# A scratch table that holds x beside the node sums, and one wide gather where there were two

## The diff under test

The scratch table gets rows of 1 KB: x in the first half, z in the second. Each fill of zeros writes only the z halves, and beside each of the first 25 fills a DMA copies 2,048 rows of x (the last one 848) from the input into the x halves, from DRAM to DRAM, also on ScalarE's queue. The scatter of z and the loads of the chunks and of the last 80 rows address the z halves. The last part gathers one whole row of 1 KB for each listed node, and VectorE reads both halves from the same tile.

```diff
--- before.py
+++ after.py
@@ -73,6 +73,8 @@
 LB = 10
 LOOK_UNIT, EDGE_UNIT = 6, 13
 SPAN = LR * P
+XRUN = 16
+XPIECES = -(-N // (P * XRUN))
 ZROWS = 16
 NZ = 2 * IT * P * ZROWS
 PADROW = N + 176
@@ -125,7 +127,9 @@
 
     TB = nc.dram_tensor("part_rows", [NSEG + 1, 3 * D], f32).ap()
     TB3 = TB.rearrange("r (f c) -> (r f) c", c=D)
-    ZF = nc.dram_tensor("z_of_nodes", [NZ, D], f32).ap()
+    XZ = nc.dram_tensor("x_and_z_of_nodes", [NZ, 2 * D], f32).ap()
+    XZ2 = XZ.rearrange("r (f c) -> (r f) c", c=D)
+    XZ3 = XZ.rearrange("r (f c) -> r f c", c=D)
 
     SEA = nc.dram_tensor("sorted_features", [T * P, DE], f32).ap()
     SLD = nc.dram_tensor("src_low_rows", [T, P], f16).ap()
@@ -148,7 +152,7 @@
         SX = sb("SX", [P, 6 * 4 * D], f32)
         S = SX[:, 0:BODY * P].rearrange("p (j w) -> p j w", w=P)
         listed = lambda a: SX[:, a * CT:(a + 1) * CT]
-        LZ = ECS_[:, 0:2 * WRING * D].rearrange("p (j w) -> p j w", w=D)
+        LZ = ECS_[:, 0:4 * WRING * D].rearrange("p (j w) -> p j w", w=2 * D)
         US = SX[:, BODY * P:BODY * P + 2 * CW]
         ET = sb("ET", [P, 2, CW], bf16)
         FAR = US[:, 0:HALF * P].rearrange("p (j w) -> p j w", w=P)
@@ -379,8 +383,9 @@
         RBANK = SG + HP
         LN_ROWS = LCH * SPAN
         xv = x[0:LN_ROWS, :].rearrange("(g p r) c -> g p (r c)", p=P, r=LR)
-        zv = ZF[0:LN_ROWS, :].rearrange("(g p r) c -> g p (r c)", p=P, r=LR)
-        zfill = ZF.rearrange("(g p q r) c -> g p q (r c)", p=P, q=ZROWS // CG, r=CG)
+        zv = XZ3[0:LN_ROWS, 1, :].rearrange("(g p r) c -> g p r c", p=P, r=LR)
+        zfill = XZ3[:, 1, :].rearrange("(g p q) c -> g p q c", p=P, q=ZROWS)
+        xfill = XZ3[:, 0, :]
         ov = out[0:LN_ROWS, :].rearrange("(g p r) c -> g p (r c)", p=P, r=LR)
         one = lambda ap, g: ap[bass.ds(g, 1)]
         rows4 = lambda ap: ap.rearrange("o p j c -> (o p) j c")
@@ -541,7 +546,7 @@
             e.wait_ge(s["ecs_full"], n_s + 2)
             e.sem_inc(s["tick_sp"], 1)
             e.dma_start(RX[0:LREST, 0, :], x[N - LREST:N, :]).then_inc(s["rest_in"], 16)
-            e.dma_start(RZ[0:LREST, :], ZF[N - LREST:N, :]).then_inc(s["rest_in"], 16)
+            e.dma_start(RZ[0:LREST, :], XZ3[N - LREST:N, 1, :]).then_inc(s["rest_in"], 16)
 
             def load_chunk(c):
                 b = c % RING
@@ -550,7 +555,7 @@
                 e.dma_start(XL[:, b, :], xv[c]).then_inc(ld_xz[b], 16)
                 if c >= ZRING:
                     e.wait_ge(s["ln_stat"], c - ZRING + 1)
-                e.dma_start(ZL[:, c % ZRING, :], zv[c]).then_inc(ld_xz[b], 16)
+                e.dma_start(ZL[:, c % ZRING, :].rearrange("p (r c) -> p r c", c=D), zv[c]).then_inc(ld_xz[b], 16)
 
             for c in range(LCH):
                 load_chunk(c)
@@ -588,7 +593,7 @@
             g.affine_select(out=ident[:, :], in_=ident[:, :], compare_op=ALU.not_equal, fill=1.0, base=0, pattern=[[1, P]], channel_multiplier=-1).then_inc(s["const"], 1)
             last_node = e.snap(e.to_reg(N - 1))
             last_row = e.snap(e.to_reg(NSEG))
-            last_sum = e.snap(e.to_reg(NZ - 1))
+            last_sum = e.snap(e.to_reg(2 * NZ - 1))
             last_part = e.snap(e.to_reg(3 * (NSEG + 1) - 1))
             bad = unsorted(e)
             with e.If(bad > 0):
@@ -630,7 +635,7 @@
                                          bounds_check=last_node, oob_is_err=False).then_inc(gat[u % 2 * 4 + j // 2], 16)
 
             n_s = seg_steps(e)
-            e.wait_ge(s["cleared"], 32 * IT)
+            e.wait_ge(s["cleared"], 32 * IT + 16 * XPIECES)
             e.wait_ge(s["sc_ready"], 1)
             def scatter_step(i):
                     for b in (0, 1):
@@ -640,7 +645,7 @@
                         e.sem_inc(s["pool_tick"], 1)
                         for j in range(CG):
                             c = q * CG + j
-                            g.indirect_dma_start(ZF, bass.IndirectOffsetOnAxis(ap=sum_rows[:, c:c + 1], axis=0), HS3[:, b, j, 3 * D:4 * D], None,
+                            g.indirect_dma_start(XZ2, bass.IndirectOffsetOnAxis(ap=sum_rows[:, c:c + 1], axis=0), HS3[:, b, j, 3 * D:4 * D], None,
                                                  bounds_check=last_sum, oob_is_err=False).then_inc(scat[b], 16)
             nested(e, n_s, 0, CIT, scatter_step)
             n_e, n_l, n_q, n_s2, n_m, n_b = list_counts(e, (UNITS_R, UNITS_L, PAIRS, UNITS_S, UNITS_M, BLOCKS_M))
@@ -689,9 +694,8 @@
                         e.wait_ge(s["z_added"], q - WRING + 1)
                     for w in (0, 1):
                         b = 2 * q + w
-                        for to, table in ((LZ[:, 2 * r + w, :], ZF[0:N, :]), (G[:, 2 * r + w, 0:D], x)):
-                            g.indirect_dma_start(to, None, table, bass.IndirectOffsetOnAxis(ap=node_u[:, b:b + 1], axis=0),
-                                                 bounds_check=last_node, oob_is_err=False).then_inc(final_here[r], 16)
+                        g.indirect_dma_start(LZ[:, 2 * r + w, :], None, XZ[0:N, :], bass.IndirectOffsetOnAxis(ap=node_u[:, b:b + 1], axis=0),
+                                             bounds_check=last_node, oob_is_err=False).then_inc(final_here[r], 16)
 
             def last_rows(lo, hi):
                 for b in range(2 * lo, 2 * hi):
@@ -780,7 +784,11 @@
 
             def clear_sums(u):
                 for q in (0, 1):
-                    e.dma_start(zfill[2 * clear_at.index(u) + q], ZERO[:, :].unsqueeze(1).to_broadcast([P, ZROWS // CG, CW])).then_inc(s["cleared"], 16)
+                    e.dma_start(zfill[2 * clear_at.index(u) + q], ZERO[:, 0:D].unsqueeze(1).to_broadcast([P, ZROWS, D])).then_inc(s["cleared"], 16)
+                    lo = (2 * clear_at.index(u) + q) * P * XRUN
+                    if lo < N:
+                        hi = min(lo + P * XRUN, N)
+                        e.dma_start(xfill[lo:hi, :].rearrange("(a r) c -> a r c", r=XRUN), x[lo:hi, :].rearrange("(a r) c -> a r c", r=XRUN)).then_inc(s["cleared"], 16)
 
             row_ones(0)
             for u in range(UNITS):
@@ -1429,7 +1437,8 @@
             n_s = seg_steps(e)
             link(v.tensor_scalar(ints[:, :], ti[:, :], 1023, None, ALU.bitwise_and))
             link(v.tensor_copy(nodec[:, :], ints[:, :]))
-            link(v.scalar_tensor_tensor(out=sum_rows[:, :], in0=nodec[:, :], scalar=float(PADROW), in1=nodes[:, :], op0=ALU.add, op1=ALU.min))
+            link(v.scalar_tensor_tensor(out=nodec[:, :], in0=nodec[:, :], scalar=float(PADROW), in1=nodes[:, :], op0=ALU.add, op1=ALU.min))
+            link(v.tensor_scalar(sum_rows[:, :].bitcast(i32), nodec[:, :], 2.0, 1.0, ALU.mult, ALU.add))
             e.sem_inc(s["sc_ready"], 1)
 
             edge_split(0)
@@ -1625,13 +1634,13 @@
                 b = t % 2
                 for q in range(t * LB // 2, (t * LB + n) // 2):
                     r = q % WRING
-                    e.wait_ge(final_here[r], final_base[r] + 64 * (q // WRING + 1))
+                    e.wait_ge(final_here[r], final_base[r] + 32 * (q // WRING + 1))
                     for o in (2 * q, 2 * q + 1):
                         own = own_row(o, W1)
-                        v.scalar_tensor_tensor(out=own, in0=own, scalar=inv_l[:, o:o + 1], in1=LZ[:, 2 * r + o % 2, :], op0=ALU.mult, op1=ALU.add).then_inc(s["z_made"], 1)
+                        v.scalar_tensor_tensor(out=own, in0=own, scalar=inv_l[:, o:o + 1], in1=LZ[:, 2 * r + o % 2, D:2 * D], op0=ALU.mult, op1=ALU.add).then_inc(s["z_made"], 1)
                     e.wait_ge(s["z_made"], 2 * q + 2)
                     own = own_rows(2 * q, 2, W1)
-                    v.tensor_tensor(own, own, G[:, 2 * r:2 * r + 2, 0:D], ALU.add).then_inc(s["z_added"], 1)
+                    v.tensor_tensor(own, own, LZ[:, 2 * r:2 * r + 2, 0:D], ALU.add).then_inc(s["z_added"], 1)
                 e.wait_ge(s["z_added"], (t * LB + n) // 2)
                 for r in range(n):
                     last = v.bn_stats(stat_l[:, b, r, :], own_row(t * LB + r, W1))
```

## What the kernel has to compute

```python
def _edge_conv(x, src, dst, edge_attr, W, b, denom):
    msg = jnp.concatenate([x[src], edge_attr], axis=1) @ W + b
    s = jax.ops.segment_sum(msg, dst, num_segments=x.shape[0])
    return s / denom[:, None]

denom = jnp.maximum(counts, 1.0)
h = _edge_conv(x, src, dst, edge_attr, W0, b0, denom)
outputs = [h]
for W, b in ((W1, b1), (W2, b2), (W3, b3)):
    cat = jnp.concatenate(outputs, axis=1)
    z = _edge_conv(cat, src, dst, edge_attr, W, b, denom)
    outputs.append(z)
x = _layernorm(x + outputs[-1], axis=-1)
```

## Where the time went without the edit

| what | value |
|---|---|
| time, median of 3 runs | 1292.64 us (1292.28 to 1294.42) |
| profiled execution, its own time | 1291.53 us |
| profiled execution, span | 1289.8 us |
| busy: PE, DVE, ACT, POOL | 507.3, 774.0, 454.8, 794.2 us |
| DMA moved | 203.12 MB, mean 157 GB/s |
| granted TensorE clock, mean | 0.655 |

### Its profile

The page is one execution under the profiler, slowest core; times in us unless marked ns, Lnnn a source line. Parts: engine busy times, 40 slices in busy tenths (PEclk is TensorE's granted clock), DMA queues, the critical chain, the costliest instruction groups (busy, mean ns, idle before and its releaser), DMA issues.

```text
span 1289.8 us, 14305 instructions
## 1 busy us (share of the span) xinstructions
PE 507.3 (39%) x2914; PEld 382.9 (30%) x2932; DVE 774.0 (60%) x2873; ACT 454.8 (35%) x1063; POOL 794.2 (62%) x729
## 2 busy tenths in 40 slices
PE   2445636676765677766634102410244420000000
PEld 1444524454543344534324102310244420000000
DVE  7787898777776566575738636854678832333100
ACT  7544532334322244523315245523555510212100
POOL 6887744656523356646566486447666547777775
PEclk9566765665567799978867555755567665555555
DMA  2565634658502346534466397749777621111111
GB/s 61 181 234 172 150 89 158 229 174 278 205 16 100 127 150 213 175 118 142 151 242 215 100 267 269 264 124 268 255 278 265 222 79 50 50 51 51 40 52 35
DMA packets 93500, 203.12 MB, mean 157 GB/s; under 512 B 19838, under 2 KB 57175, under 8 KB 93375
## 3 DMA queue, kind: packets, MB, share of 16 engines
q1 hardware_dynamic: 46686, 102.01, 22.7%
q0 software_dynamic: 27584, 44.82, 13.8%
q10 hardware_dynamic: 19104, 54.92, 11.3%
HBM read 91.51 MB, written 110.90 MB: 157 GB/s over the span
## 4 chain that ended last, share of the span: by engine, by line
DVE 34%; POOL 15%; PE 14%; DMA 13%; issue 12%; ACT 7%; DVEq 3%; SPq 0%; POOLq 0%; ACTq 0%
DMA area<-z_of_nodes 7%; ACT area L835 5%; POOL G L693 5%; POOL EC L693 5%; POOL out_rows L700 5%; DMA out_rows<-area 4%; DVE area L1176 3%; DVE AC L1535 3%; PE hp L1844 3%; PE segp L1756 2%; PE segp L1844 2%; DVE area L1550 2%; DVE area L1196 2%; DVE area L1102 2%; DVE area L1302 2%
## 5 line engine op out<-in xcount | busy, mean ns | idle before, releaser
L629 POOL DMA_INDIRECT G<-x_in,srci x196 | 221.4, 1130 | 121.8 <-issue 62.2
L643 POOL DMA_INDIRECT z_of_nodes<-area,sum_rows x144 | 144.7, 1005 | 149.5 <-ACT area L813 67.1
L835 ACT ACTIVATE area<-area,AC 128x128 f32<-128x128 f32 x390 | 153.2, 479 | 14.7 <-DVE AC L1557 13.3
L673 POOL DMA_INDIRECT part_rows<-UT,AC x48 | 83.0, 1730 | 67.1 <-DVE UT L1618 53.1
L1550 DVE TENSOR_TENSOR area<-area 128x1664 f32<-128x1664 f32 x30 | 56.7, 1890 | 97.7 <-DMA area<-z_of_nodes 97.7
L660 POOL DMA_INDIRECT G<-part_rows,s0r x70 | 82.0, 1171 | 45.8 <-issue 16.8
L1963 PE MATMUL segp<-ZERO 128*128 128x390 f16 (+1 forms) x34 | 16.2, 475 | 212.8 <-DVE EC L1571 166.4
L1756 PEld LDWEIGHTS segp<-SX,G 128*128 128x128 f32 x392 | 93.0, 322 | 8.8 <-ACT SX L764 3.6
L1756 PE MATMUL segp<-SX,G 128*128 128x128 f32 x392 | 92.0, 409 | 3.2 <-ACT SX L764 3.2
L813 ACT ACTIVATE area<-hp,zero,inv 128x512 f32<-128x512 f32 x36 | 28.0, 777 | 160.5 <-PE hp L1844 133.8
L693 POOL DMA_INDIRECT EC<-z_of_nodes,idx x60 | 60.1, 1002 | 37.8 <-DVEq L1692 19.9
(11 more groups left out here) (462 smaller groups left out, 1620.0 us busy)
## 6 DMA issues: line engine op xcount, KB each, us to landing
z_of_nodes<-ZERO ACTq DMA_DIRECT2D x28, 1024.0 KB
part_rows<-area SPq DMA_DIRECT2D x36, 768.0 KB, 3.7
area<-x_in SPq DMA_DIRECT2D x30, 832.0 KB, 4.5
area<-z_of_nodes SPq DMA_DIRECT2D x30, 832.0 KB, 6.7
out_rows<-area ACTq DMA_DIRECT2D x30, 832.0 KB, 3.7
part_rows<-ZERO SPq DMA_DIRECT2D x14, 768.0 KB
area<-src_low_rows SPq DMA_DIRECT2D x28, 224.0 KB, 3.5
G<-x_in,srci POOLq DMA_INDIRECT x196
```

The lines of the kernel that those rows point to most:

```text
L629: g.indirect_dma_start(G[:, slot, 0:D], None, x, bass.IndirectOffsetOnAxis(ap=srci[:, c:c + 1].bitcast(u32), axis=0), bounds_check=last_no ...
L643: g.indirect_dma_start(ZF, bass.IndirectOffsetOnAxis(ap=sum_rows[:, c:c + 1], axis=0), HS3[:, b, j, 3 * D:4 * D], None, bounds_check=last_ ...
L673: g.indirect_dma_start(TB3, bass.IndirectOffsetOnAxis(ap=l2_at[k - 1][:, b:b + 1], axis=0), own_row(b, w), None, bounds_check=last_part, o ...
L835: last = a.activation(XL[:, b, k], XL[:, b, k], ACT.Identity, bias=shift[:, b, r:r + 1], scale=rs[:, b, r:r + 1])
```

## Expected

The prediction took GpSimd's queue of 120 narrow gathers alone to bound the kernel's last stretch. It summed 1292.6 - 78 (gathers) + 27 (z loads) + 20 (front) = 1262 us, 8 times in 10 between 1225 and 1302.

## Measured

The kernel now needs 2.9% less time.

| | before | after |
|---|---|---|
| time, median | 1291.77 us (10 runs, 1288.06 to 1296.76) | 1253.68 us (9 runs, 1246.16 to 1262.31) |
| ratio | | 0.9705, 95% interval 0.9674 to 0.9736 |
| profiled execution, span | 1289.8 us | 1253.3 us |

The kernel became 3% faster. Rows of the page after follow: the DMA queues (packets, MB, share of 16 engines), the costliest groups (busy us, mean ns of one, then idle before and its releaser), and one DMA issue (median us to landing).

The account below looks back on a forecast made before the run.

Parts of the forecast that it names:

- The halved gathers: Last stretch, set by GpSimd's queue: one gather a block instead of two removes 60 issues of about 1.31 us, 78 us.
- The z loads in pieces of 512 B: Layer-norm chunks: 512 B pieces add 1.1 us to each z load; VectorE waits for 24 of 30, costing about 27 us.
- The front: Kernel's start: x copies and narrow zero fills add 138 us of all 16 engines, past 289 us; charged 20 us.
- The strongest way to a slower kernel: Chunks add 3 us or more each, front's copies hold ScalarE's queue and gathers 30 us: some 1335 us, chance 0.18.

## Looking back

### Why the prediction was right

The forecast was 1262 us; 1253.7 us was measured. The main cause of the gain: in its last part the kernel is paced by GpSimd's issues of indirect DMAs, about 1.31 us each for rows of 512 B as for rows of 1 KB, and 60 of 120 fell away. With the two narrow gathers put back alone, and all the rest of the change kept, the kernel took 1332.3 us, 78.7 us more than with the wide one.

- **The halved gathers, forecast -78 us.** Right, the mechanism too. From the first to the last of these gathers it takes 77.6 us instead of 154.4, 76.8 us less. A wide gather cost GpSimd 998 ns in the median, a narrow one 997, plus 0.30 us between two. VectorE was forecast to keep up and did, with 44 us of work in those 78 us.
- **The z loads in pieces of 512 B, forecast +27 us.** The mechanism was right, the term too large by half. It was 1.1 us of all DMA engines more for each load, for the 24 loads that VectorE waited on. The rate of the engines was taken from two queues, 22 and 16 GB/s an engine, and 832 KB over 16 engines come by these to 0.9 us more and not 1.1; that 1.1 was then measured is chance. SyncE's queue took 26.0% of 1253.3 us, 325.9 us of 16 engines, against 22.7% of 1289.8 us, 292.8 us: 33.1 us over 30 loads, 1.10 us each. But the stretch of the chunks grew by 18.2 us, 0.6 us a chunk. With contiguous loads in the chunks it was 349.7 us, against 351.3 before and 369.5 changed, and the total fell to 1230.9 us. The DMA share of that stage was 0.77 (0.71 before), so there was room for part of the added engine time beside the path; that it went there is an inference, not shown by a run of its own.
- **The front, forecast +20 us.** The size was right (21.0 us), and in good part by luck: 20 us was a charge without a sum behind it, the engine time was overrated, and the way it reaches the path was not the one argued. The forecast added 138 us of 16 engines for copies and narrow fills. ScalarE's queue shows 106 us: 251.9 us after (20.1% of 1253.3) against 145.7 before (11.3% of 1289.8). About 85 of these are the copies (251.9 less 166.8 us, its time with the copies moved to SyncE and the second stage), 21 the fills. The forecast reckoned with a delay of the x gathers, softened because they are issued ahead. What sat on the path was ScalarE held by its own DMA issues, 3.4 us for a copy in the median, up to 5.7, with the one-hot rows of the next unit waiting behind them: of the stretch from 30 to 420 us, these issues make 30% of the chain that ended last (19.4% copies, 10.3% fills), and 0% before. That had been named only in the sentence on a slower kernel.
- **Is it the held queue, or the full DMA engines by themselves?** The held queue, as far as the runs reach. That it is held because the engines are full is inferred from the issue times below. With the same copies issued by SyncE instead of ScalarE the front was as long (first scatter of z at 419.0 us against 418.0), at a DMA share of 1.05 from 40 to 117 us against 1.03. But in that stretch TensorE was on time: 312 matmuls, against 316 before the change and 264 with the copies on ScalarE, and the look-up began at 112.9 us, against 113.2 and 123.2. The loss came behind it: twelve copies held SyncE for 68.7 us, 5.7 us each, the loads for the look-up stood behind them, and VectorE waited 16.9 us for one; by the end of the look-up 16.5 us were lost. A build whose copies have nothing urgent behind them in the front was not run. The Trainium skill states in "DMA: Bandwidth & Descriptors", section "Issuing engines are not separate DMA queues", that the DMAs of all issuing engines run on the same 16 engines, and that spreading them saves only the sequencer's time, which is "usually small relative to the DMA itself". The runs agree with the first half: either queue fills the engines alike, 1.03 and 1.05. On the second they differ for full engines: 0.54 us for an issue behind a pause and 3.4 us in the median for a copy, as long as a copy's own share of the 85 us of all engines.
- **The copies' price is not only the front's.** Moved out of the front into the second stage they left 14.6 us of the front's 21.0 free, and took 8.8 us back there, at a DMA share of 0.75; the whole took 1247.1 us, not told apart from 1253.7. The fills alone cost the other 6.4 us, about as much as profiles of one and the same front differ (416.3 to 422.3 us).
- **The strongest way to a slower kernel** wanted the z rate halved and 3 us or more on each chunk, and the front 30 us longer by a held ScalarE. The chunks had 0.6 us each and not 3; the front was held in the way it says, for 21 us. The Trainium skill, in "DMA: Bandwidth & Descriptors", section "Specifications", gives 512 B and more as the size for line rate. By that rule the z loads would have cost nothing; the measured 1.10 us of all engines on top of some 2.4 us decides against it.

What stays open: whether it is the copies' 25.6 MB or their cut into 512 B pieces that fills the engines from 40 to 117 us, since a copy in large pieces was not tried, and what full engines cost the front when no urgent work stands behind the copies.

The stages in us: front +21.0, chunks +18.2, last gathers -76.8, all others together +1.1; in sum the -36.5 us by which the profiled span shrank. Of the 8.3 us between the forecast and the result, 8.8 are the chunks' term (27 against 18.2); the others nearly cancel.

### What to carry to other kernels

Where a stretch is paced by the issue of indirect DMAs and the DMA engines have room (a share of 0.36 here with rows of 1 KB), count instructions and not bytes: laying two tables side by side halves the issues, provided something with spare time pays for building the combined table. Here it was paid in DMA at two places, 21 us in the front and 18 us in later loads that lost their contiguity, half of the gain. Before bulk copies are put on a queue, look at the DMA share of that stretch: once the engines are full, the engine that issues the copies is held by each of them, and everything behind them in its program comes late. Moving them to another queue frees the first and holds the second, so ask what stands behind them there: on ScalarE it was the one-hot rows, on SyncE the loads for the look-up. And when a variant comes out at the same total, look where it lost the time before you call the cause the same.

### What the runs showed of the hardware

- A gather of 128 rows of 1 KB took GpSimd as long as one of 512 B: 998 and 997 ns in the median, with about 0.3 us to the next.
- The issue of a 1 MB DMA on ScalarE's queue lasted 0.54 us behind a pause; behind others, in a front whose DMA share was 1.03 from 40 to 117 us, a copy's took 3.4 us in the median and up to 5.7 us. On SyncE's queue it was up to 7.3 us.
- With the copies on SyncE's queue the share from 40 to 117 us was 1.05 and the work that did not wait behind them kept its time: 312 matmuls against 316 at a share of 0.64.
- Pieces of 512 B cost engine time against longer ones: the z load of 832 KB rose by 1.10 us of 16 engines, from an estimated 2.4 us (at the 21.8 GB/s an engine of SyncE's queue before the change, 2.2 KB a packet) to 3.5, about 34 ns a piece. The copies from DRAM to DRAM came to 27 ns a piece (85 us times 16 over 50,000).
